# Expert tiles of 128 rows in place of 256, with the first product in two halves

**Profiler page.** One profiled execution on the slowest core, in us unless ns is written; L12 is line 12 of the kernel. 1 busy time (PEld: TensorE's weight loads), 2 busy tenths in 40 slices (PEclk: granted clock), 3 DMA queues, 4 the chain that ended last, 5 costly groups with the idle time before them and its releaser, 6 DMA issues.

```text
span 1223.5 us, 28597 instructions
## 1 busy us (share of the span) xinstructions
PE 1062.2 (87%) x9470; PEld 930.8 (76%) x9471; DVE 782.8 (64%) x1816; ACT 371.7 (30%) x550; POOL 419.5 (34%) x308
## 2 busy tenths in 40 slices
PE   0899989888988988988988971699999999999994
PEld 0688878777877877877877860498999899998994
DVE  7666777678678668668767855355556555555552
ACT  4423322322322323223232210333344333443331
POOL 3422033123213412312413312244444545445443
PEclk9899989889889988988988985899999999999997
DMA  9445343253254264355346331136223233232322
GB/s 350 152 138 181 113 164 136 94 194 110 90 197 151 77 219 172 100 192 180 131 153 213 109 124 35 37 41 185 44 46 51 48 50 47 43 51 48 51 43 26
DMA packets 60552, 140.32 MB, mean 115 GB/s; under 512 B 13552, under 2 KB 40432, under 8 KB 51184
## 3 DMA queue, kind: packets, MB, share of 16 engines
q1 hardware_dynamic: 43424, 119.15, 28.2%
q0 software_dynamic: 17104, 20.85, 10.5%
HBM read 112.06 MB, written 27.92 MB: 114 GB/s over the span
## 4 chain that ended last, share of the span: by engine, by line
PE 62%; DVE 21%; issue 7%; DMA 5%; ACT 3%; DVEq 0%; POOL 0%; POOLq 0%; SPq 0%; ACTq 0%
PE PS L996 5%; PE PS L999 5%; PE PS L997 5%; PE PS L1000 5%; PE PS L998 5%; PE PS L1068 5%; PE PS L1097 5%; PE PS L1099 5%; PE PS L1070 5%; PE PS L1098 5%; PE PS L1069 5%; DVE newton L688 5%; DVE W L720 3%; ACT W L554 2%; DMA table<-entry,slots 2%
## 5 line engine op out<-in xcount | busy, mean ns | idle before, releaser
L996 PE MATMUL PS<-R,W 128*128 128x257 f16 x1024 | 289.5, 283 | 4.1 <-DVE W L720 4.1
L997 PE MATMUL PS<-R,W 128*128 128x256 f16 x1024 | 288.1, 281 | 0.0
L999 PE MATMUL PS<-R,W 128*128 128x257 f16 x1024 | 288.0, 281 | 0.0
L998 PE MATMUL PS<-R,W 128*128 128x257 f16 x1024 | 288.0, 281 | 0.0
L1000 PE MATMUL PS<-R,W 128*128 128x256 f16 x1024 | 287.5, 281 | 0.0
L465 POOL DMA_INDIRECT table<-entry,slots x64 | 83.8, 1309 | 471.9 <-DVE slots L810 240.1
L623 ACT ACTIVATE R<-PS,b 128x256 f32<-128x256 f32 x312 | 131.0, 471 | 253.5 <-PE PS L1070 253.5
L511 POOL DMA_INDIRECT out<-stage,dest x78 | 132.3, 1696 | 206.7 <-DMA out<-stage,dest 107.1
L720 DVE SCALAR_TENSOR_TENSOR W<-W 128x2048 f16<-128x2048 f32 x64 | 148.6, 2321 | 59.3 <-ACT W L554 59.3
L554 ACT ACTIVATE W<-W 128x2048 f16<-128x2048 f32 x64 | 122.0, 1906 | 193.6 <-PE PS L1000 193.6
L1068 PE MATMUL PS<-R,W 128*128 128x256 f16 x624 | 170.1, 273 | 3.0 <-issue 1.6
(11 more groups left out here) (137 smaller groups left out, 1415.7 us busy)
## 6 DMA issues: line engine op xcount, KB each, us to landing
W<-adj_u SPq DMA_DIRECT2D x64, 1024.0 KB, 6.6
stage<-w_all SPq DMA_DIRECT2D x32, 512.0 KB, 4.5
W<-w_split SPq DMA_DIRECT2D x8, 1024.0 KB, 5.3
W<-x SPq DMA_DIRECT2D x4, 1024.0 KB, 11.1
xt<-x SPq DMA_DIRECT2D x16, 256.0 KB, 7.0
xn_rows<-xnt_hl SPq DMA_DIRECT2D x16, 256.0 KB
out<-x1t SPq DMA_DIRECT2D x16, 256.0 KB
w_split<-stage_h SPq DMA_DIRECT2D x16, 256.0 KB, 4.0
```

Source lines behind the costliest of these rows:

```text
L996: pe.matmul(a[:, 0:D + 1], high[h][:, s], ch[:, jt, 0:D + 1], start=on, stop=False)
L997: pe.matmul(a[:, 0:D], high[h][:, s], cl[:, jt, :], start=False, stop=False)
L998: pe.matmul(a[:, 0:D + 1], low[h][:, s], ch[:, jt, 0:D + 1], start=False, stop=off)
L999: pe.matmul(m[:, 0:D + 1], mask[h][:, s], ch[:, jt, 0:D + 1], start=on, stop=False)
```

**Timings so far.**

| what | value |
|---|---|
| median of three executions | 1222.93 us |
| span of the profiled execution | 1223.5 us |
| TensorE busy | 1062.2 us (87%) |
| TensorE weight loads | 930.8 us (76%) |
| VectorE busy | 782.8 us (64%) |
| ScalarE busy | 371.7 us (30%) |
| GpSimd busy | 419.5 us (34%) |
| TensorE busy, 900 to 1000 us | 100.00 us, granted clock 1.00 |
| VectorE, ScalarE, GpSimd busy, 900 to 1000 us | 57.56, 39.64, 49.32 us |

**Computes.**

```python
def gnn(cur, inc0):                        # cur = layernorm(x), inc0 = adj, 4096 x 4096
    head = (inc0 > 0).astype(f32)
    head = head / max(sqrt(sum(head * head, -1)), 1e-12)
    inc = inc0 + head
    return (inc @ cur) / sum(inc, -1)

def ffn(x):                                # D = 256, DFF = 1024, E = 8, K = 2
    p = softmax(x @ router_w.T)
    w, idx = top_k(p, 2); w = w / (sum(w) + 1e-9)
    h = relu(einsum('lc,efc->lef', x, w1) + b1)
    y = einsum('lef,ecf->lec', h, w2) + b2
    return sum(take(y, idx) * w)

x = x + gnn(layernorm(x), adj)
x = x + ffn(layernorm(x))
```

**Patch.** Tiles have 128 rows, and there are 71 in place of 39 (a fixed number, enough for any routing). `SUB`, the blocks of 128 rows in a tile, is 1 in place of 2. A tile's first product is signalled in two halves of four blocks of 128 hidden units each, in place of four quarters of two blocks of 256 columns; its four banks of PSUM are two pairs that alternate by tile. The moving side of each matmul of the first product has 128 columns in place of 256; that of the second product keeps 256. Scratch arrays for the list of tiles move to `stage`, with a wait for the last weight split.

```diff
@@ -39,7 +39,7 @@
 LNG = 4
 LNT = NT // LNG
-TT = 256
+TT = 128
 SUB = TT // P
 TILES = (K * N + (TT - 1) * E) // TT
 EROWS = N
@@ -51,6 +51,8 @@
 EW = 4 * MATS
 CH = MATS // 2
 LAST = (TILES - 1) // 2
+HQ = 2
+FQ = FC // HQ
@@ -180,11 +182,9 @@
         end = sb("end", [P, E])
         jump = sb("jump", [P, E])
         ti = sb("ti", [1, TILES])
-        past, pj = (a[0:1, 0:TILES * E].rearrange("p (t e) -> p t e", e=E) for a in (
-            num[:, :, :].rearrange("p u d -> p (u d)"), sums[:, :, :, :].rearrange("p u s d -> p (u s d)")))
-
-        te = sb("te", [1, TILES])
-        tr = sb("tr", [1, TILES])
+        past, pj = (stage[0:1, b, 0:TILES * E].rearrange("p (t e) -> p t e", e=E) for b in range(2))
+
+        te, tr = (stage[0:1, b, TILES * E:TILES * (E + 1)] for b in range(2))
         tile_expert = sb("tile_expert", [1, TILES], I32)
         tile_row = sb("tile_row", [1, TILES], I32)
         listed = sb("listed", [P, TILES, SUB, 2], I32)
@@ -199,10 +199,10 @@
         logits = PS[:, 6, 0:2 * E].rearrange("p (u e) -> p u e", u=2)
         rank = PS[:, 7, 0:2 * E].rearrange("p (u e) -> p u e", u=2)
         total = PS[:, 7, 2 * E:3 * E]
-        h1 = [PS[:, q, :] for q in range(4)]
-        yp = [PS[:, 4, :], PS[:, 5, :]]
+        h1 = [[PS[:, 2 * b + q, :] for q in range(HQ)] for b in range(2)]
+        yp = [PS[:, 4, 0:SUB * D], PS[:, 5, 0:SUB * D]]
         last_yp = [PS[:, 4, :], PS[:, 6, :]]
-        xT = [PS[:, 6, :].bitcast(F16), PS[:, 7, :].bitcast(F16)]
+        xT = [PS[:, 6 + b, 0:DC * TT].bitcast(F16) for b in range(2)]
         adj_in = [sem(f"adj_in{k}") for k in range(4)]
@@ -616,19 +616,19 @@
                 j = 2 * m + b
                 e = act.value_load(tile_expert[0:1, bass.ds(j, 1)], min_val=0, max_val=E - 1)
-                for q in range(4):
-                    wait(act, h1_ready, 4 * j + q + 1)
-                    wait(act, hl_ready, 4 * j + q - 3)
-                    for f in range(2 * q, 2 * q + 2):
+                for q in range(HQ):
+                    wait(act, h1_ready, HQ * j + q + 1)
+                    wait(act, hl_ready, HQ * (j - 1) + q + 1)
+                    for f in range(FQ * q, FQ * (q + 1)):
                         ins = act.activation(h32[:, f * TT:(f + 1) * TT],
-                                             h1[q][:, (f % 2) * TT:(f % 2 + 1) * TT], ACT.Relu,
+                                             h1[b][q][:, (f % FQ) * TT:(f % FQ + 1) * TT], ACT.Relu,
                                              scale=H_UP / (W_UP * CUR_UP), bias=b1[:, bass.ds(e * FC + f, 1)])
                     ins.then_inc(relu_ready, 1)
             def x_parts(m, b):
                 j = 2 * m + b
                 wait(act, xt_ready, j + 1)
-                wait(act, h1_ready, 4 * (j - 1))
+                wait(act, h1_ready, HQ * (j - 1))
                 act.activation(xs[b], xT[b], ACT.Copy).then_inc(xs_ready, 1)
             act.wait_ge(small_in, 48)
@@ -886,6 +886,7 @@
             def row_b(a):
                 return a[0:1, :].unsqueeze(1).to_broadcast([1, TILES, E])
+            dve.wait_ge(wlow_ready, 2 * NPAIR)
             then(dve.tensor_tensor(past, ti[:, :].unsqueeze(2).to_broadcast([1, TILES, E]),
                                    row_b(end), ALU.is_ge))
             then(dve.tensor_tensor(pj, past, row_b(jump), ALU.mult))
@@ -907,11 +908,11 @@
             def h_parts(m, b):
                 j = 2 * m + b
                 wait(dve, yp_ready, j - 1)
-                for q in range(4):
-                    s = slice(q * 512, (q + 1) * 512)
-                    wait(dve, relu_ready, 4 * j + q + 1)
+                for q in range(HQ):
+                    s = slice(q * FQ * TT, (q + 1) * FQ * TT)
+                    wait(dve, relu_ready, HQ * j + q + 1)
                     dve.tensor_copy(hh[b][:, s], h32[:, s]).then_inc(hh_ready, 1)
-                    wait(dve, hh_ready, 4 * j + q + 1)
+                    wait(dve, hh_ready, HQ * j + q + 1)
                     dve.tensor_tensor(hl[b][:, s], h32[:, s], hh[b][:, s], ALU.subtract).then_inc(hl_ready, 1)
             def outputs(m, b, banks=None):
@@ -1057,10 +1058,10 @@
                 e = pe.value_load(tile_expert[0:1, bass.ds(j, 1)], min_val=0, max_val=E - 1)
                 wait(pe, w_in, W_LOADED * e + W_LOADED)
                 wait(pe, xs_ready, j + 1)
-                for q in range(4):
-                    wait(pe, relu_ready, 4 * j + q - 3)
-                    for f in range(2 * q, 2 * q + 2):
-                        o = h1[q][:, (f % 2) * TT:(f % 2 + 1) * TT]
+                for q in range(HQ):
+                    wait(pe, relu_ready, HQ * (j - 2) + q + 1)
+                    for f in range(FQ * q, FQ * (q + 1)):
+                        o = h1[b][q][:, (f % FQ) * TT:(f % FQ + 1) * TT]
                         for c in range(DC):
                             x_high, x_low = (xs[b][:, (h * DC + c) * TT:(h * DC + c + 1) * TT]
                                              for h in range(2))
@@ -1089,8 +1090,8 @@
                 wait(pe, y_ready, j - 1)
                 for s in range(SUB):
                     for f in range(FC):
-                        if s == 0 and f % 2 == 0:
-                            wait(pe, hl_ready, 4 * j + f // 2 + 1)
+                        if s == 0 and f % FQ == 0:
+                            wait(pe, hl_ready, HQ * j + f // FQ + 1)
                         fs = slice(f * TT + s * P, f * TT + (s + 1) * P)
                         o = (banks[s] if banks else yp[b])[:, s * D:(s + 1) * D]
                         w2h, w2l = (part(e, w, f * D, D) for w in (2, 3))
```

**After the run.** New time over old: 1.140, so slower.

The changed kernel took 1394.60 us, the median of four executions (1391.05 to 1399.36), against 1223.57 us (1215.92 to 1226.21). The ratio is 1.140, with a 95% interval of 1.135 to 1.145: it is 171 us slower. The first lines are from the page of the kernel after; they answer to the cuts of the span in 40 slices that were shown of before. The second stage begins in the 23rd slice. The last two are groups of instructions: busy time and mean ns of one, then idle time before it and what ended it.

What follows compares the result with a forecast made beforehand. The prediction took TensorE to bound the second stage, narrowly ahead of the loop through GpSimd. Its sum was 1223 - 33 - 5 - 2 + 8 = 1191 us, with a range of 1174 to 1224.

Steps and rivals of the forecast that it cites:

- its dearest rival: Second stage: GpSimd's loop at 8.9 us makes the tile 6.2 us, the kernel 1238 us; slower by over 1%: chance 0.12.
- the sum for a tile: TensorE, second stage: 48 matmuls of 128 columns, 24 of 256 and 4 transposes make a 128-row tile 5.5 us.
- The forecast for 71 tiles: Second stage on TensorE: 71 tiles of 128 rows take 393 us for 426, saving 33 us.
- a doubt on 128 columns: TensorE's 128-column matmuls: weight loads might not hide; at 64 ns a pair, only 6 us of the saving remains.
- The rival named: Second stage: GpSimd's put, gather and landing might set the pace, 7.8 us against 8.2 allowed; no separate chance given.
- The small terms: Outside the steady tiles: 8 us added for gathers stalled by weight loading; 5 us less at the end, 2 filling the pipeline.

**Why the prediction was wrong.**

**The main cause.** TensorE's own instruction stream became the limit. In the changed kernel each triple of matmuls carries two register instructions for the address of its weights, and each product a load of its expert from memory. With all weight addresses fixed in the program, and matmuls, weight loads and waits as they are, the changed kernel took 1185.8 us for 1394.6: those addresses, in that stream, are 209 us. The forecast was 1191 us, and the measured 1394.6 us lies above even the 1238 us that it gave its dearest rival. The kernel before, with 256 rows in a tile, took the same time with fixed addresses (1224.2 us beside 1220.3) and kept its tile of 10.93 us.

**Why it was hidden before.** A triple with two register instructions needs about 0.25 us of the stream, as the first product shows wherever the stream has no lead. Three matmuls of 256 columns take 0.33 us, three of 128 take 0.17. How many register instructions there are follows from the instruction counts on the profile's pages: fixed addresses take 3408 from the changed kernel (34878 to 31470), 48 for each of 71 tiles, and 1872 from the kernel before (28597 to 26725), 48 for each of 39. The first lines of four pages, the changed kernel and the kernel before, each with register and then with fixed addresses:

```profile
span 1396.0 us, 34878 instructions
span 1184.0 us, 31470 instructions
span 1223.5 us, 28597 instructions
span 1222.4 us, 26725 instructions
```

So a tile of 256 rows had no more of them than one of 128: 24 of its 32 triples hold two each, and eight of its second product none, since its second block of rows takes its weights at the addresses worked out for the first. Halving the tile halved the array's work to 5.5 us and took no register instruction and no load of the expert from the stream, and there are 71 tiles for 39.

An estimate from these numbers: the 24 triples are 6.0 us of the new tile's 8.61, so some 2.6 us go to the two loads of the expert, the waits, the transposes and the loop. The old tile has the same, or 8.8 us with its four quarters, as a tile of 128 rows took with quarters and the old banks, and eight triples and four transposes more, for which the stream needs at most 0.17 and 0.06 us each, the pace at which they start with fixed addresses; that is at most 10.4 us, under the 10.93 us that the array needed. The traces agree. Before, the register instruction for the first matmul of a first product began 0.19 to 0.91 us ahead of that matmul (20 tiles from 880 to 1100 us); after, it begins 0.10 to 0.11 us ahead in every tile of that stretch, so the matmul follows as soon as its address is there. The lead was thin at that point, and no busy share showed it, since register instructions are not counted. What the 0.25 us of a triple are made of, no run separates.

**The step that failed** was the sum for a tile, 48 x 0.056 + 24 x 0.109 + 4 x 0.056 = 5.5 us. It put the instructions between the matmuls at nothing, without a reason. The 56 ns came from the transposes, which read fixed addresses; in the first product a matmul takes 86 ns, and the product 4.02 us where it takes 2.62 with fixed addresses, which is 1.4 of the 3.1 us missing. The sum also let the products follow each other without a gap, as before; with register addresses the two gaps add 1.7 us. The forecast for 71 tiles, 33 us less, became about 181 us more for the stage. It held a doubt on 128 columns, that a weight load might not hide under them. That doubt was wrong: with fixed addresses, loads and matmuls of 128 columns start every 56 ns. The Trainium skill, "TensorE: Matmul & The Clock Gate", has two figures: its section "Wait — 56ns, not 53.3ns?" gives 55.8 ns for matmuls in a row at full clock, and the run with fixed addresses agrees with 55.8 (2.624 us for 47 steps); the 81 ns that its section "Back-to-back issue gap" gives for pairs of a weight load and a matmul is not borne out where addresses are fixed.

**The rival named** was the loop through GpSimd: put, gather, landing, at an estimated 7.8 us with 8.2 us allowed. It was not what made the kernel slower. With the addresses fixed the kernel ran a tile of 5.52 us, the 5.5 us of the sum, and GpSimd kept up: its gathers landed 1.1 to 1.4 us before they were needed. In the changed kernel it rests over 5 us in every tile. So the margin was narrow, if wider than the 0.4 us of the prediction, and it held.

**The small terms.** The prediction added 8 us for tiles held up while the last experts' weights load. With fixed addresses one gather took 5.38 us to land, from its row in the chain of waits, and the tile behind it lost 4.6 us; with the loads of the expert gone as well, two tiles lost 7.2 us:

```profile
874.09 5.38 DMA R<-xn_rows,tok
```

Of the 4.6 us the wait itself was 2.3. Another 1.6 came after it: TensorE stood still for most of the 2.8 us from 877.5 us on, the granted clock then read 0.50 (1.2 GHz) from 880.3 to 883.7 us, and the second product took 4.1 us in place of 2.5. Two stretches of that run, TensorE's busy time after the length and the granted clock third from the end:

```profile
877.50:880.30 2.80, 0.40 (x4) 0.23 (x4) 2.25 (x5) 1.49 (x5) 0.28 (x1) 1.00 0.70 153
880.30:883.70 3.40, 3.31 (x16) 2.40 (x17) 0.17 (x2) 0.25 (x1) 2.30 (x2) 0.50 0.88 305
```

In the changed kernel itself no tile was held up so, since the slower pace left room. The end of the kernel is 7.0 us shorter and its second stage starts 1.3 us sooner, for a forecast of 5 and 2. With the stream relieved, the whole came to 1186 us for the forecast 1191, and the second stage to 398.8 us from its first matmul's start to its last's, for 393 and the 8 added. The terms of the sum were right for the array and about right for the queues, and the sum left out the stream that feeds them.

**What to carry to other kernels.**

Before narrowing matmuls or tiles, count what TensorE's stream does between them: register instructions for addresses that depend on data, loads of a register from memory, waits and branches. A busy share of 100% with no gaps does not show how near that stream is to its limit; take the pace per matmul from a stretch with the same kind of addresses, not from one with fixed ones. A cheap test is the same kernel with fixed addresses: where it gains nothing, as at 256 columns here, the stream is hidden, and where it gains 209 us, it is the limit. The instructions that the program loses by it, divided by the tiles, tell how many stand in a tile: here 48, whether it had 256 rows or 128.

**What the runs showed of the hardware.**

- Weight loads and matmuls of 128 columns, both at fixed addresses, start every 55.8 ns at the full clock, and loads of 128 columns hide wholly.
- A triple of matmuls of 128 columns with two register instructions takes about 0.25 us of TensorE's stream, longer than the 0.17 us that the array needs for it. The stream can run ahead of the array: after a second product of 2.5 us it had the lead for twelve matmuls.
- Where TensorE had worked 0.4 of 2.8 us, the granted clock fell from 1.00 to 0.50: a wait of 2.3 us for one gather cost the tile 4.6 us in all.
- Loading the expert from memory cost 0.68 us where the stream was the limit (the tile fell from 8.61 to 7.93 us with one of the two gone), and nothing where it was not.
- The releaser that the profile names for a gap can be a bystander: the 0.68 us put down to VectorE went away with a load on TensorE.
